# Attention and FFN layer on eight cores: the first chunk's attention dealt out among the Q tiles, its score banks apart from the tile banks, and the projection bias added by DMA

## The diff under test

- The 36 prologue tiles rotate over the four banks 0 to 3, by which was taken longest ago. Scores use 5/6 in the prologue too.
- The first chunk's attention gets one slot after every second beat, the last three slots after every beat. The four projections stand after tiles 24, 28, 32 and 33 of 0 to 35; no tiles are held back for the end as five were.
- The layer norm of a projection is a step of its own, two beats after the projection, in the prologue and in the FFN. The normalized output follows it by three beats, the transposes by four.
- The bias was added on GpSimd from a tile in SBUF (`tensor_tensor`, 16 times); it is now added by a DMA that accumulates from DRAM into the row buffer. In the prologue the loads of the row buffers are released by the landing of the third chunk's x, no longer by the projection weights, and stand ahead of the down weights in GpSimd's list.
- The copies of K to partitions 64 to 127 (ScalarE) and of V (VectorE) start together, and the V transposes come two beats after the KV tile, no longer one.

```diff
+PROJ_AFTER = (24, 28, 32, 33)
+OUT, TR = 3, 4
@@ make_order
-    def q_bank():
-        qn[0] += 1
-        return 5 + qn[0] % 2
+    def next_bank():
+        b = min(range(4), key=lambda i: taken[i])
+        taken[b] = len(order)
+        return b
 
     def next_pair():
-        pairs[0] += 1
-        return 2 * (pairs[0] % 2)
+        b = min((0, 2), key=lambda i: max(taken[i:i + 2]))
+        taken[b] = taken[b + 1] = len(order)
+        return b
...
             if k < NU:
-                put("S", u, sb)
+                put("S", u, 5)
...
+    for t in range(NTC):
+        put("x0", 0, t)
+        put("bias", 0, t)
     put("wd", 0)
     put("wd", 1)
-    for t in range(NTC):
-        put("x0", 0, t)
...
-    att = Attn(0, (0, 2))
-    n_hold = 5
-    head, hold = pro[:-n_hold], pro[-n_hold:]
...
-    for i, f in enumerate(head):
-        f()
-        tick()
...
-        while not att.done() and i >= nxt:
-            att.slot()
-            att.settle()
-            nxt += 1.6
-        if att.k >= 12 and started < 2 and i >= 20:
-            proj(0, started)
-            tick()
-            started += 1
-    while not att.done():
-        att.slot()
-        att.settle()
-    while started < NTC:
-        proj(0, started)
...
-    for f in hold:
-        f()
-        tick()
-    flush()
-    put("wd", 2)
+    def inputs():
+        n = 0
+        for c in range(NCK):
+            for j in range(-1, NPAIR):
+                if j < 0:
+                    put("KV", c, next_bank())
+                    later(2, lambda c=c: between.append(("VT", c)))
+                else:
+                    put("Q", c, j, next_bank())
+                yield
+                if n in PROJ_AFTER:
+                    yield from project(0, PROJ_AFTER.index(n))
+                n += 1
...
     def project(c, t):
-        put("proj", c, t, next_pair())
+        pb = next_pair()
+        put("proj", c, t, pb)
         yield
-        later(3, lambda: put("out1", c, t))
-        later(4, lambda: between.append(("x2T", c, t)))
-        if t < 2:
-            later(4, lambda: put("x0", c, t + 2))
-            later(9, lambda: put("bias", c, t + 2))
         yield
+        put("ln1", c, t, pb)
+        later(OUT, lambda: put("out1", c, t))
+        later(TR, lambda: between.append(("x2T", c, t)))
+        if c > 0 and t < 2:
+            later(2, lambda: put("x0", c, t + 2))
+            later(7, lambda: put("bias", c, t + 2))
+
+    att = Attn(0)
+    due = 2
+    for beat, _ in enumerate(inputs()):
+        tick()
+        if beat == due and not att.done():
+            att.slot()
+            att.settle()
+            due += 2 if att.k < NU else 1
+        elif between:
+            put(*between.pop(0))
+    put("wd", 2)
+    while late or between:
+        tick()
+        while between:
+            put(*between.pop(0))
@@ VectorE
-                elif kind == "proj":
+                elif kind == "ln1":
                     _, c, ti, b = step
-                    v.wait_ge(s_bias, place["bias", c, ti])
+                    v.wait_ge(d_bias[proj_rb(c, ti)], 16 * x0_n[c, ti])
@@ GpSimd
                 elif kind == "bias":
                     _, c, ti = step
-                    if c == 0 and ti == 0:
-                        g.wait_ge(d_brep, 16)
-                    r = rb_sb[:, proj_rb(c, ti), :]
-                    g.wait_ge(d_x0[proj_rb(c, ti)], 16 * x0_n[c, ti])
-                    g.tensor_tensor(r, r, brep_sb[:, :], ALU.add).then_inc(s_bias, 1)
+                    rb = proj_rb(c, ti)
+                    g.wait_ge(d_x0[rb], 16 * x0_n[c, ti])
+                    g.dma_start(rb_sb[:, rb, :], brep_d[:, :],
+                                accum_op=ALU.add).then_inc(d_bias[rb], 16)
@@ SyncE
                     if c == 0 and ti == 0:
-                        y.wait_ge(d_wp[1], 16)
+                        y.wait_ge(d_x[2][0], 16)
```

More of the change, by code:

```diff
@@ L66, in make_order @@
     clock = [0]
-    qn = [0]
-    pairs = [0]
+    taken = [-4, -3, -2, -1]
+    between = []
     def put(*step):
@@ L85, in flush, with __init__ @@
             tick()
-    def q_bank():
-        qn[0] += 1
-        return 5 + qn[0] % 2
+    def next_bank():
+        b = min(range(4), key=lambda i: taken[i])
+        taken[b] = len(order)
+        return b
     def next_pair():
-        pairs[0] += 1
-        return 2 * (pairs[0] % 2)
[L95 to L100, removed]
+        b = min((0, 2), key=lambda i: max(taken[i:i + 2]))
+        taken[b] = taken[b + 1] = len(order)
+        return b
     class Attn:
-        def __init__(self, c, banks):
-            self.u0, self.banks, self.k, self.due = NU * c, banks, 0, None
+        def __init__(self, c):
+            self.u0, self.k, self.due = NU * c, 0, None
         def done(self):
@@ L111, in slot @@
             self.k += 1
-            sb = self.banks[k % len(self.banks)]
             if 0 <= k - 2 < NU:
@@ L119, in slot @@
             if k < NU:
-                put("softmax", u, sb)
+                put("softmax", u, 5)
             if 0 <= k - 1 < NU:
@@ L128, in settle @@
                 self.due = None
-    def proj(c, t, d_out=3, d_tr=5):
-        put("proj", c, t, next_pair())
-        later(d_out, lambda: put("out1", c, t))
-        later(d_tr, lambda: put("x2T", c, t))
     def gu(c, m):
@@ L159, in make_order @@
         put("wgu", gm)
+    for t in range(NTC):
+        put("x0", 0, t)
+        put("bias", 0, t)
     put("wd", 0)
     put("wd", 1)
-    for t in range(NTC):
-        put("x0", 0, t)
[L165 to L169, removed]
-    att = Attn(0, (0, 2))
-    n_hold = 5
-    head, hold = pro[:-n_hold], pro[-n_hold:]
-    started = 0
-    nxt = 2.0
-    for i, f in enumerate(head):
-        f()
-        tick()
-        if i == 16:
-            for t in range(NTC):
-                put("bias", 0, t)
-        while not att.done() and i >= nxt:
-            att.slot()
-            att.settle()
-            nxt += 1.6
-        if att.k >= 12 and started < 2 and i >= 20:
-            proj(0, started)
-            tick()
-            started += 1
-    while not att.done():
-        att.slot()
-        att.settle()
-    while started < NTC:
-        proj(0, started)
-        tick()
-        started += 1
-    for f in hold:
-        f()
-        tick()
-    flush()
-    put("wd", 2)
+    def inputs():
[11 more added lines that the diff above has]
+                n += 1
     def chunk(c):
@@ L218, in project @@
     def project(c, t):
-        put("proj", c, t, next_pair())
+        pb = next_pair()
+        put("proj", c, t, pb)
         yield
-        later(3, lambda: put("out1", c, t))
-        later(4, lambda: between.append(("x2T", c, t)))
-        if t < 2:
-            later(4, lambda: put("x0", c, t + 2))
-            later(9, lambda: put("bias", c, t + 2))
-        yield
-    between = []
+        yield
+        put("ln1", c, t, pb)
[19 more added lines that the diff above has]
+            put(*between.pop(0))
     for c in range(NCK - 1):
-        att = Attn(c + 1, (5,))
+        att = Attn(c + 1)
         for beat, _ in enumerate(chunk(c)):
@@ L298, in use_of @@
     return ("down", step[1], step[2])
[L301 to L307, removed]
 def build_program():
@@ L324, in build_program @@
     turn = bank_turns(order)
-    place = places(order)
     pair = {use_of(s): s[3] for s in order if s[0] in ("proj", "G", "down")}
@@ L344, in build_program @@
         x2s_sb = sb("x2s", [128, NX2, DM], BF16)
-        brep_sb = sb("brep_sb", [128, DM], F32)
         tb_sb = sb("tb", [128, NTB, CT], F32)
@@ L384, in build_program @@
         s_ident, s_consts, s_pool = sem("ident"), sem("consts"), sem("pool")
-        s_vtmp, s_khi = sem("vtmp"), sem("khi")
+        s_khi = sem("khi")
         s_max, s_recip, s_norm = sem("rowmax"), sem("recip"), sem("norm")
         s_tanh = sem("tanh")
-        s_neg, s_sq, s_rstd, s_out = sem("negmean"), sem("sq"), sem("rstd"), sem("out")
-        s_bias = sem("bias")
+        s_sq, s_rstd, s_out = sem("sq"), sem("rstd"), sem("out")
         s_last = sem("lastv")
@@ L392, in build_program @@
         d_x = [[sem("x0a"), sem("x0b")], [sem("x1")], [sem("x2")], [sem("x3")]]
-        d_wkv, d_brep = sem("dwkv"), sem("dbrep")
+        d_wkv = sem("dwkv")
         d_wq = [sem(f"dwq{j}") for j in range(NPAIR)]
@@ L398, in build_program @@
         d_x0 = [sem(f"dx0{r}") for r in range(NRB)]
+        d_bias = [sem(f"dbias{r}") for r in range(NRB)]
         d_st = [sem(f"dst{r}") for r in range(NRB)]
@@ L421, in build_program @@
         for s in order:
-            if s[0] == "proj" or (s[0] == "down" and s[4] == NSUB - 1):
-                ln_n["LN1" if s[0] == "proj" else "LN2", s[1], s[2]] = len(ln_n)
+            if s[0] == "ln1" or (s[0] == "down" and s[4] == NSUB - 1):
+                ln_n["LN1" if s[0] == "ln1" else "LN2", s[1], s[2]] = len(ln_n)
         out_n = {}
@@ L477, in tensor_program @@
                         t.wait_ge(s_ident, 2)
```

(9 more changed lines are left out.)

## The computation

```python
q = x @ q_w.T                      # 16 heads of 64
k, v = split(x @ kv_w.T)           # one head of 64 each
for each head and window of 256 tokens:
    out = softmax(q @ k.T * 0.125) @ v
x = layernorm(x + out @ proj_w.T + proj_b)
h = silu(x @ (w_gate/127).T) * (x @ (w_up/127).T)
x = layernorm(x + h @ (w_down/127).T)
```

## Where the time went without the edit

| what | value |
|---|---|
| time, median of 3 runs | 765.37 us (765.32 to 767.12) |
| time of the profiled execution | 769.07 us |
| its span, slowest core (5) | 767.3 us |
| spans of the eight cores | 757.1 to 767.3 us |
| mean granted TensorE clock of the cores | 0.977 to 0.990 |
| TensorE matmul busy | 724.3 us, 94% |
| VectorE, ScalarE, GpSimd busy | 413.7, 255.4, 125.5 us |
| first gate tile of the first FFN begins | 150.73 us |

### One profiled run, no edit

One profiled execution on the slowest core, in us unless ns is written; L12 is line 12 of the kernel. 1 busy time (PEld: TensorE's weight loads), 2 busy tenths in 40 slices (PEclk: granted clock), 3 DMA queues, 4 the chain that ended last, 5 costly groups with the idle time before them and its releaser, 6 DMA issues.

```text
span 767.3 us, 12160 instructions; the slowest of 8 cores (757.1 to 767.3 us)
## 1 busy us (share of the span) xinstructions
PE 724.3 (94%) x4072; PEld 338.2 (44%) x4072; DVE 413.7 (54%) x821; ACT 255.4 (33%) x763; POOL 125.5 (16%) x205
## 2 busy tenths in 40 slices
PE   5986697999999999999999999999999999999996
PEld 3333243444444444444444444444444444444442
DVE  0568465467777623477778332877685333434222
ACT  1444343245445311354544111454452111111012
POOL 7004000111221301111312111113013012111000
PEclk8988789999999999999999999999999999999999
DMA  8999110063333300443323110634233013444011
GB/s 122 168 171 406 53 56 1 1 220 127 121 111 110 111 28 28 176 149 116 130 91 129 38 56 27 247 112 138 83 110 111 29 55 139 163 143 159 1 56 55
DMA packets 21514, 83.35 MB, mean 109 GB/s; under 512 B 2384, under 2 KB 2384, under 8 KB 20432
## 3 DMA queue, kind: packets, MB, share of 16 engines
q0 software_dynamic: 16704, 65.81, 28.8%
q1 hardware_dynamic: 4608, 16.52, 5.7%
q10 hardware_dynamic: 144, 0.26, 0.1%
HBM read 54.53 MB, written 8.39 MB: 82 GB/s over the span
## 4 chain that ended last, share of the span: by engine, by line
PE 85%; DVE 7%; issue 3%; ACT 2%; DMA 1%; POOL 0%; DVEq 0%; ACTq 0%; POOLq 0%
PE ps L443 46%; PE ps L600 20%; PE ps L557 8%; PE ps L525 4%; PE ps L540 3%; DVE nm L667 2%; PE ps L509 2%; DVE eb L679 2%; ACT eb L797 2%; DMA xb<-xfc 1%; PE ps L611 1%; DVE rb L628 1%; PE ps L470 1%; PE ps L567 1%; DVE x2s L648 0%
## 5 line engine op out<-in xcount | busy, mean ns | idle before, releaser
L443 PE MATMUL ps<-xb,wgu_sb 128*128 128x512 bf16 x1536 | 341.5, 379 | 0.0
L443 PEld LDWEIGHTS ps<-xb,wgu_sb 128*128 128x128 bf16 x1536 | 145.9, 98 | 178.8 <-issue 10.2
L600 PE MATMUL ps<-wdres,hbuf 128*128 128x512 bf16 x720 | 158.6, 379 | 0.0
L797 ACT ACTIVATE eb<-ps,nm 128x256 bf16<-128x256 f32 x256 | 118.0, 473 | 83.0 <-DVE nm L667 83.0
L710 DVE SCALAR_TENSOR_TENSOR tb<-tb,ps 128x512 f32<-128x512 f32 x96 | 65.7, 684 | 84.1 <-ACT tb L820 84.1
L600 PEld LDWEIGHTS ps<-wdres,hbuf 128*128 128x128 bf16 x720 | 69.7, 98 | 83.3 <-issue 1.2
L778 ACT ACTIVATE x2s<-rb,ln 128x1024 bf16<-128x1024 f32 x31 | 35.6, 1148 | 192.2 <-DVE ln L633 192.2
L888 POOL DMA_DIRECT2D wgu_sb<-wgu x96 | 53.4, 560 | 240.0 <-PE ps L443 240.0
L820 ACT ACTIVATE tb<-ps 128x512 f32<-128x512 f32 x96 | 57.4, 600 | 103.0 <-PE ps L443 102.9
L667 DVE TENSOR_REDUCE nm<-ps 128x4 f32<-128x1024 f32 x64 | 77.7, 1214 | 1.4 <-PE ps L509 1.4
L715 DVE SCALAR_TENSOR_TENSOR hbuf<-tb,ps 128x512 bf16<-128x512 f32 x96 | 66.0, 687 | 22.9 <-PE ps L443 15.7
(11 more groups left out here) (76 smaller groups left out, 365.7 us busy)
## 6 DMA issues: line engine op xcount, KB each, us to landing
wgu_sb<-wgu POOLq DMA_DIRECT2D x96, 512.0 KB, 3.5
rb<-xtm SPq DMA_DIRECT2D x16, 512.0 KB, 6.0
y<-rb SPq DMA_DIRECT2D x15, 512.0 KB, 2.6
wdres<-wd POOLq DMA_DIRECT2D x3, 2048.0 KB, 61.6
hbuf<-wq POOLq DMA_DIRECT2D x8, 256.0 KB, 15.0
wpsb<-wp POOLq DMA_DIRECT2D x2, 1024.0 KB, 39.0
xb<-xfc POOLq DMA_DIRECT2D x2, 512.0 KB, 9.4
xb<-xfc POOLq DMA_DIRECT2D x1, 1024.0 KB, 25.0
```

The costliest lines, as they stand in the source:

```text
L443: last = t.matmul(out, lhs, rhs, start=i == 0, stop=i == len(pieces) - 1, tile_position=tpos)
L600: mm = t.matmul(bank(b + n)[:, 0:512], H_v[:, k, ti * 128:(ti + 1) * 128], wd_sb[:, k, n * 512:(n + 1) * 512], start=k == 0, stop=k == HC - 1)
L797: ex = s.activation(e_sb[:, u % NE, x, :], bank(b + h)[:, wt * 256:(wt + 1) * 256], AF.Exp, bias=nm_sb[:, u % 4, x:x + 1], accum_out=sums_ ...
```

## On the chip

The edit saved 3.1% of the run time.

| | before | changed |
|---|---|---|
| time | 765.79 us (median of 4) | 0.9686 of before, 95% interval 0.966 to 0.9713: 741.7 us |
| profiled execution | 769.07 us | 742.45 us |
| its span, slowest core | 767.3 us (core 5) | 740.7 us (core 1) |
| median of the cores of either die | 760.9 and 760.3 us | 738.1 and 739.6 us |
| mean granted TensorE clock of the cores | 0.977 to 0.990 | 0.991 to 0.996 |

The gain is 0.0314 x 765.8 = 24 us (22 to 26) and the 741.7 us are the ratio times the median before. The ratio leaves out executions in which one die was slowed by its clock.

The account below looks back on a forecast made before the run. TensorE was taken to bound the kernel, so only the prologue could gain: 111 us of work plus 13 left over end it at 124 instead of 150.7, so 765.4 - 27 = 738.5 us, range 730 to 750.

Parts of the forecast that it names:

- the adds: Prologue: the GpSimd adds, which ran in the stretch in which VectorE was busiest, go; no separate size given.
- some 40 us: Prologue: TensorE waits and half clock beyond the 111 us of work; the change removes the causes of most of both.
- the 111 us of work at the full clock: Prologue needs at full clock: x lands at 14.3 us, tiles 62.1, attention units 17.9, projections 13.8, transposes about 3.
- slots at every second tile fit one score pair: Prologue: a slot with two tiles is 4.6 us of TensorE, into which one unit's softmax should just fit.
- The rival: Prologue: single score pair stops TensorE every slot; prologue ends at 153 us, time 768 us; slower by over 0.3%: chance 0.03.
- four tile banks let copies lag: Prologue: with four banks for tiles, the copies out of them may come late; no separate size given.
- The sum: Prologue: 111 us of work plus 13 us left of waits and lower clock ends it at 124 us, a gain of 27.
- 3 us at the end: Prologue's end: about 3 of the 40 us stay, as only two tiles now cover the last layer norm.
- 4 for late inputs and tight slots: Prologue: 4 of the 40 us estimated to stay for late inputs and tight slots.
- 6 of lower clock: Prologue: 6 of the 40 us estimated to stay as lower TensorE clock.
- The FFN's part: Behind the prologue, from the first gate tile: its time was to stay within 1 us.

## Looking back

### Why the prediction was right, and where its sum was off

**The main cause.** The 24 us come from the prologue, from three parts of the change of about equal size, which nearly add up: waits of TensorE that these parts remove, and the half clock behind them. The bias by DMA instead of GpSimd adds brought 7.3 us on the kernel before, and 6.8 us were lost when the adds were put back into the changed one. The K and V copies side by side, with the V transposes one beat later, are worth 7.0 us (lost when undone) to 8 us (gained on top of the bias). The order of slots, projections and layer norms, with the earlier loads of the row buffers, brought 7.4 us with all else undone; 0.0113 or 8.7 us lie between the kernel with the bias and the copies alone and the changed kernel, which has the new banks too. Each of these figures is uncertain by 2 to 3 us; by the median core of the profiled executions they are, in the same order, 5 and 7, 7 and 7.5, and 8 and 9 us. The new banks brought nothing in the new order: with the old ones the changed kernel took 0.967 of the time before, against 0.9686 with the new.

**Right: where the gain lies, and its mechanism.** The prediction said that TensorE bounds the kernel, that only the prologue could gain, and that some 40 us of it beyond the 111 us of work at the full clock were waits and half clock. From 15 us to the first gate tile TensorE's idle time fell from 24.7 to 7.2 us and its busy time, for the same matmuls, from 112.7 to 101.2 us, at a granted clock of 0.97 instead of 0.88. A wait can cost twice: behind 5.3 us of waiting for the scalings eight transposes took 1.01 us instead of 0.61, and behind a wait of 3.7 us a projection took 6.55 us where the next took 3.62.

**Right: slots at every second tile fit one score pair.** The prediction let one pair of score banks serve all slots, since a unit's softmax should fit into a slot and two tiles. From 36 to 91 us in the changed kernel TensorE was busy for 54.91 of 55 us. The rival, that the single score pair would stop TensorE in every slot and give 768 us, is refuted by the 20 us from 60 us on, of which TensorE was busy for 19.94.

**Right in sign, too loose in its reason: the adds.** The prediction named them only as running where VectorE was busiest, busy for 16.1 of 20 us. That took an effect for the reason: 6.4 of the 16.1 us were the adds' own doing. On the slowest core, beside four adds (62.1 to 71.4 us), four bf16 scalings from SBUF to SBUF took 7.24 us instead of 0.87, while a copy out of PSUM kept its 0.69 us and a row maximum its 1.21, and TensorE waited 5.3 us for the scalings. That is worth 7 of 24 us. The Trainium skill, SBUF — State Buffer, Who interferes with whom, says that VectorE in a two-port mode and GpSimd take one shared port pair as a lock for a whole instruction, the other waiting. The trace agrees on the lock: three scalings took 2.37 to 2.45 us each, as long as one add (2.33 to 2.35), the last took 0.27 us once the adds had ended, and the operations that read PSUM went on. That the scalings ran in such a mode no trace shows.

**Wrong: the banks as a cause.** "One score pair suffices" held, but "four tile banks let copies lag" had no value: two tile banks and two score pairs gave the same time, with 7.6 us idle instead of 7.2. That holds in the new order; the new banks in the old order were not tried. There they might have been worth something, as TensorE waited 3.7 us before its first projection for a pair that the scores held.

**Left out: the K and V tiles.** The sum did not price the copies in series at all, though they were worth as much as the adds. In the kernel before TensorE waited 3.8 us for the copy of V and 4.8 us for that of its transposes, in seven waits, and behind the longest, of 1.8 us, eight transposes took 1.01 us instead of 0.61.

**Off by 3 us: the size, and partly luck.** Forecast were 27 us of gain and 738.5 us; measured were 24 us and 741.7, inside the range. The prologue's end before was read as 150.7 us, which is the last Q tile; the first gate tile starts at 152.3. What would be left of waits and low clock was estimated well: 3 us at the end, 4 for late inputs and tight slots, 6 of lower clock, to end at 124 us. It ended at 123.4: the two waits at the end were 2.8 us, the rest of the idle time 4.4, which leaves some 5 for the clock. The FFN's part did not stay within 1 us. It grew by 2.3 us on the slowest core: 1.5 us more busy time, as the first gate tile ran at the half clock behind the two waits (3.27 instead of 1.89 us), and 0.8 us more idle time. So the profiled spans differ by 26.6 us, near the forecast 27 because the errors cancel: 1.6 us at the start and 0.6 at the end of what the prologue gained, against 2.3 in the FFN's part. The measured 24 us are less because the profiled execution of before was a slow one: it took 769.07 us, 3.3 above the median, with the slowest core at a clock of 0.977 and its first gate tile 7 us behind the median core's. On the median core the spans differ by 760.6 - 738.9 = 22 us. It is luck, too, that the sum did not suffer from the worthless banks and the missing copies: it was not added up from what each part removes, but guessed as what would be left.

**Open.** Why the clock fell ahead of the first gate tile on five cores and not on three, with the same two waits, no run shows. Within the order, the even slots, the places of the projections and the layer norm as its own step were not tried apart; nor were the copies side by side and the later V transposes.

### What to carry to other kernels

Count a wait of the bounding engine together with the clock that it costs: here 17.5 us of idle time less came with 11.5 us less of busy time for the same work. Where the time is that of the slowest core, look at the others before reading a gain from one: the prologue ended at 142.1 to 152.3 us on the eight cores, and the one in the profile was the last. Before a change of banks or buffers, look in the waits for who ends them; here the better order, on the old banks, left nothing for the new ones to gain. An engine with spare time is not free help: four adds on GpSimd, idle until then, stopped an operation of another engine that a third waited for.

### What the runs showed of the hardware

- GpSimd's fp32 adds in SBUF held up VectorE's bf16 SBUF scalings for the length of an add each (2.37 to 2.45 us against 0.27, beside adds of 2.33 to 2.35): 7.24 and 8.75 us instead of 0.87 for four on the slowest cores of the kernel before and of the changed kernel with the adds put back. The adds themselves kept their length, and operations of VectorE that read PSUM were not slowed.
- An accumulating DMA of 512 KB into SBUF took 5.5 us in the median over the changed kernel and 13.0 us for the four in its prologue, where the DMA share was 1.01 to 1.09 from 20 to 80 us; no wait of TensorE or VectorE is put down to it.
- From 160 to 730 us the changed kernel's eight cores all had a granted clock of 1.00, with TensorE busy for 561 to 566 of the 570 us.
